# Two loops on the engines written out: the heads of a delta-rule stage and the experts of a first MoE

**Trace summary.** How to read it: one execution, slowest core, us unless ns; L and a number is a source line. 1 busy time by engine, 2 the same in 40 slices (tenths; PEclk the granted TensorE clock), 3 DMA queues, 4 the chain that set the end, 5 groups by cost and what they waited for, 6 DMA issues and landing times. The chain is left out here.

```text
span 1853.4 us, 31187 instructions
## 1 busy us (share of the span) xinstructions
PE 1673.4 (90%) x9564; PEld 1232.4 (66%) x9564; DVE 1179.4 (64%) x2682; ACT 902.5 (49%) x2397; POOL 605.2 (33%) x877
## 2 busy tenths in 40 slices
PE   3789999999998999999899899999869979996797
PEld 2467778776776877778687677877755545555575
DVE  5468677685876778587676768768245444443345
ACT  0565756656564665656566475665121113341121
POOL 1415435253442535344253433524010012220303
PEclk9999999999999999999999999999689987786898
DMA  2010010101101010010101101000011070000412
GB/s 70 9 36 15 26 40 7 34 15 28 39 4 38 7 34 16 26 39 7 36 7 34 20 22 39 7 16 15 3 41 43 25 300 31 1 1 1 145 55 91
DMA packets 120761, 66.00 MB, mean 36 GB/s; under 512 B 91393, under 2 KB 111745, under 8 KB 120449
## 3 DMA queue, kind: packets, MB, share of 16 engines
q1 hardware_dynamic: 119040, 59.56, 11.6%
q0 software_dynamic: 1536, 4.20, 0.7%
HBM read 46.16 MB, written 17.56 MB: 34 GB/s over the span
## 5 line engine op out<-in xcount | busy, mean ns | idle before, releaser
L856 DVE SCALAR_TENSOR_TENSOR dr_acc<-dr_raw,dr_wh,dr_acc 128x512 f32<-128x512 f32 x384 | 306.8, 813 | 68.0 <-ACT dr_acc L721 65.5
L1075 PE MATMUL dr_pp<-xnT,dr_wh 128*128 128x512 f32 x512 | 255.5, 635 | 22.6 <-issue 16.5
L1075 PEld LDWEIGHTS dr_pp<-xnT,dr_wh 128*128 128x128 f32 x512 | 97.4, 203 | 115.5 <-issue 101.5
L680 POOL TENSOR_TENSOR dr_dT<-dr_dT,cst 128x512 f32<-128x512 f32 x64 | 88.5, 1382 | 241.3 <-DVE dr_dT L890 241.3
L666 POOL TENSOR_TENSOR dr_gm<-cst,dr_hs 128x512 f32<-128x512 f32 x64 | 77.7, 1224 | 265.9 <-PE dr_pG L1115 139.0
L1150 PEld LDWEIGHTS dr_pI<-dr_Y,dr_nl 128*64 128x64 f32 (+1 forms) x1536 | 130.9, 161 | 34.8 <-issue 26.6
L1165 PEld LDWEIGHTS dr_pI<-dr_V,dr_X 128*64 128x64 f32 (+1 forms) x1536 | 130.0, 160 | 28.6 <-issue 23.6
L1150 PE MATMUL dr_pI<-dr_Y,dr_nl 128*64 128x64 f32 (+1 forms) x1536 | 139.9, 247 | 5.6 <-DMA dr_Y<-dr_blocks_y 4.0
L720 ACT ACTIVATE dr_raw<-dr_pp 128x512 f32<-128x512 f32 x128 | 76.3, 596 | 137.8 <-PE dr_pp L1075 130.8
L1165 PE MATMUL dr_pI<-dr_V,dr_X 128*64 128x64 f32 (+1 forms) x1536 | 139.5, 247 | 1.0 <-DVE dr_V L980 0.8
L1107 PE MATMUL dr_pp<-dr_wh,xnT 128*128 128x256 f32 x512 | 123.9, 385 | 14.6 <-ACT dr_acc L721 14.6
(11 more groups left out here) (260 smaller groups left out, 3629.1 us busy)
## 6 DMA issues: line engine op xcount, KB each, us to landing
dr_wh<-in_w_head SPq DMA_DIRECT2D x16, 776.0 KB, 4.5
ex_w<-in_moe SPq DMA_DIRECT2D x18, 608.0 KB, 12.2
dr_wo<-in_w_out SPq DMA_DIRECT2D x16, 256.0 KB, 4.6
dr_sorted_x<-ex_zero SPq DMA_DIRECT2D x1, 3968.0 KB, 26.7
dr_sorted_y<-so_xt SPq DMA_DIRECT2D x31, 128.0 KB, 1.7
m_w<-in_moe SPq DMA_DIRECT2D x8, 384.0 KB, 3.0
so_xt<-dr_sorted_x SPq DMA_DIRECT2D x3, 1024.0 KB, 9.5
dr_blocks_l<-dr_nl SPq DMA_DIRECT2D x128, 16.0 KB, 1.7
```

Of the source, the lines that this page charges most:

```text
L680: pool.tensor_tensor(d, d, over(k.c(C_LE), 1, U), ALU.mult).then_inc(s_am, 1)
L856: dve.scalar_tensor_tensor(acc[q][:], raw[q][:, w:w + S], wh[at.ps][:, col:col + 1], acc[q][:], ALU.mult, ALU.add).then_inc(done[q], 1)
L1075: mm = pe.matmul(flat(ps), wh[at.ps][:, w0:w0 + P], k.xnT[:, kt, b * S:(b + 1) * S], start=(kt == 0), stop=(kt == KT - 1))
```

**Old kernel.**

| what | value |
|---|---|
| median of 3 runs | 1854.66 us (1846.56 to 1856.06) |
| the profiled execution's own time | 1855.24 us |
| its span | 1853.4 us, 31187 instructions |
| busy, TensorE matmuls | 1673.4 us, 90% of the span |
| busy, VectorE | 1179.4 us, 64% |
| busy, ScalarE | 902.5 us, 49% |
| busy, GpSimd | 605.2 us, 33% |
| instruction queues q8 and q14 | 1.47 MB and 0.77 MB, 0.3% and 0.1% of 16 DMA engines |

**Reference program.**

```python
x = x + _L0_attn_ref(_layernorm(x), ...)   # 16 key heads, 32 value heads of 128, conv of 4 taps
x = x + _L0_ffn_ref(_layernorm(x), ...)    # 8 routed experts (+ 4 that pass x on), top 2
x = x + _L1_attn_ref(_layernorm(x), ...)
x = x + _L1_ffn_ref(_layernorm(x), ...)    # 16 routed experts, 2 shared

def step(St, inp):                         # the delta rule, for each head
    q_t, k_t, v_t, g_t, b_t = inp
    St = St * jnp.exp(g_t)[..., None, None]
    v_old = jnp.einsum('bhk,bhkv->bhv', k_t, St)
    delta = (v_t - v_old) * b_t[..., None]
    St = St + k_t[..., None] * delta[:, :, None, :]
    o = jnp.einsum('bhk,bhkv->bhv', q_t, St)
    return (St, o)

g = jnp.einsum('bsh,eih->bsei', x, gate_w)  # the first MoE
u = jnp.einsum('bsh,eih->bsei', x, up_w)
act = _silu(g) * u
expert_out = jnp.einsum('bsei,ehi->bseh', act, down_w)
out = jnp.einsum('bse,bseh->bsh', w_full[..., :n_routed], expert_out)
```

**Patch.** In the function that walks the windows of the delta stage, the loop of the engines is replaced by a Python loop, which writes all 15 full windows into each engine's program with constant semaphore values and addresses. In the first MoE the loops over pairs of experts, on the computing engines and for the weight loads, are written out in the same way. The order of the work and the buffers stay as they are.

```diff
             part(PRO, None, 0, "pro")
-            for s in range(2):
-                part(WINDOW, 0, s, "full")
-            with eng.Fori(1, HK // 2 - 1) as i:
-                for s in range(2):
-                    part(WINDOW, i, s, "full")
-            part(WINDOW, HK // 2 - 1, 0, "full")
+            for H in range(HK - 1):
+                part(WINDOW, H // 2, H % 2, "full")
             part(LAST, HK // 2 - 1, 1, "last")
...
         block = ctx.enter_context(nc.Block())
-        PAIRS = m.NE // 2
 
         def experts(eng, body):
-            with eng.Fori(0, PAIRS) as i:
-                for s in range(2):
-                    body(2 * i + s, i, s)
+            for e in range(m.NE):
+                body(e, e // 2, e % 2)
 
         @block.sync
         def _(sp):
             for s in range(2):
                 sp.dma_start(w[s][:], w_dram[s]).then_inc(s_w[s], 16)
             ahead(sp)
-            with sp.Fori(0, PAIRS - 1) as i:
-                for s in range(2):
-                    nxt, done = sp.snap(2 * i + (s + 2)), sp.snap(ND * (2 * i + s + 1))
-                    src = w_dram[bass.ds(nxt, 1)].rearrange("e p n -> (e p) n")
-                    sp.wait_ge(s_down, done)
-                    sp.dma_start(w[s][:], src).then_inc(s_w[s], 16)
+            for e in range(2, m.NE):
+                sp.wait_ge(s_down, ND * (e - 1))
+                sp.dma_start(w[e % 2][:], w_dram[e]).then_inc(s_w[e % 2], 16)
```

**After the run.** The edit saved 1.5% of the run time.

| what | before | after |
|---|---|---|
| median of 6 runs each | 1854.45 us (1846.56 to 1856.06) | 1823.97 us (1819.38 to 1829.52) |
| ratio | | 0.9846, 95% interval 0.9825 to 0.9867 |
| the profiled execution's own time | 1855.24 us | 1823.95 us |
| its span | 1853.4 us, 31187 instructions | 1822.1 us, 29135 instructions |
| busy, TensorE matmuls | 1673.4 us | 1664.9 us |

A forecast was written before the change was run, and what follows sets the result against it. TensorE was taken as the engine in front, busy for 90% of the delta stage. Saving 31.6 us there (about 28.6 us of jumps, the rest register work) and zero in the first MoE gave 1823 us, range 1815 to 1833.

The forecast's parts named there:

- Five jumps at about 5.7 us: Delta stage loop over two heads: removing its five jumps back, each a TensorE stop plus slow matmuls, saves about 28.6 us.
- All engines stop together, so nothing hides it: Delta stage, where the loop jumps back: all engines pause at once, so TensorE's stop of 3.50 us is not hidden.
- The rest, about 3 us, for register work: Delta stage's 12 looped windows: of 31.6 us saved, what is not the 28.6 us of jumps is register work before waits.
- Nothing in the MoE: First MoE: expert pairs follow each other without idle time on TensorE, so writing out its loop gains zero.
- The way to the other side: straight code fetched too late, with a stop in every head: Delta stage written out: stops like 5.7 us in each of 14 heads, 80 us, near 1906 us; slower given 0.03.

**Why the prediction was right.**

The forecast was 1823 us with a range from 1815 to 1833; the median is 1823.97 us. That the two agree within 1 us is in part luck, since the interval of the ratio alone is 8 us wide. The main cause of the 30.5 us: the loop over the heads jumped back five times over a body of two heads' windows, and at each jump TensorE stood still for 3.0 to 3.6 us and then lost some 2.5 us more at its slow clock. Written out, the twelve windows that had been looped, each counted from one head's gather to the next, take 926.14 us in place of 957.97, 31.83 us less. When five near jumps (a loop of two trips over a single wait that has long been met) were put into the same five places of the written-out kernel, it stayed so: 1155.33 - 228.07 = 927.26 us.

**Five jumps at about 5.7 us.** Right. With two jumps in place of five, by a loop body of four windows, the twelve windows took 940.73 us, 17.24 us less, which is 5.75 us for each jump saved. What TensorE waited for at the jumps of the kernel before (us in total, times, longest):

```profile
PE dr_pp L1075 <- issue: 16.5, 5, 3.6
```

In the kernel after, TensorE has no such wait before these matmuls. The two halves of that price are to be seen at the first jump of the kernel before, in stretches of its span (us, busy time and count of PE, PEld, DVE, ACT, POOL, then the granted clock, the DMA share and GB/s):

```profile
417.00:420.80 3.80, 0.39 (x4) 0.15 (x2) 0.97 (x2) 0.00 (x0) 0.00 (x0) 0.86 0.25 27
420.80:426.50 5.70, 5.61 (x7) 2.52 (x8) 0.70 (x2) 1.18 (x2) 2.04 (x2) 0.50 0.66 201
426.50:432.00 5.50, 5.50 (x25) 3.32 (x25) 4.31 (x6) 3.06 (x4) 1.56 (x1) 0.99 0.00 0
```

For 3.8 us TensorE does next to nothing, then it is busy for 5.7 us at a granted clock of 0.50, that is 1.2 of 2.4 GHz, and then at 0.99. At half speed 5.7 us hold 2.85 us of work, so as much is lost again (an estimate): 3.50 us of stop and 2.85 us of slow clock make 6.35 us, and that window was 83.76 - 77.43 = 6.33 us too long. Over the five jumps the granted clock in the five us or so behind the stop was 0.50, 0.50, 0.58, 0.65 and 0.52; worked out in the same way that is some 12.4 us, and with the 16.5 us of stops 28.9, where the five windows were 28.6 us too long.

The Trainium skill's page "TensorE: Matmul & The Clock Gate", in its Part 1, lists these two clocks as TensorE's idle and busy states and says that it falls to the lower one after an idle time. The rows agree: 0.50 behind the stop, and 1.00 where the same twelve matmuls follow without one (418.57 to 424.00 us of the kernel after).

**All engines stop together, so nothing hides it.** The forecast took the stops as common to all engines. This step was only half right, and it did not touch the sum. TensorE and VectorE each have a stop of their own, and the two overlap. With the delta stage's loop left on TensorE alone nothing was gained (1854.61 us, ratio 1.0014), and TensorE stood for 3.60 us although VectorE had not stopped. With TensorE alone written out a third was gained (1842.48 us): there VectorE's stops, 2.73 and 4.11 us at one jump, made TensorE wait later, and the five windows were 1.8 to 5.1 us too long. So the whole gain needs more than TensorE written out. VectorE was never written out or looped by itself, and whether ScalarE, GpSimd and the DMA queue could keep their loops was not tried.

**The rest, about 3 us, for register work.** Right in size. Looped windows without a jump last about 77.45 us and written-out ones 77.15, which shows the price of looped code, though not that register work alone makes it; 0.30 us for each of twelve make 3.6 us, and with 28.6 us for the five jumps 32.2, where 31.8 were measured.

**Nothing in the MoE.** Right. With the delta stage alone written out and the MoE looped the kernel took 1822.11 us, ratio 0.9845, against 0.9846 with both, and the MoE took 109.10 us looped and 109.10 written out.

**The way to the other side: straight code fetched too late, with a stop in every head.** It did not come about. Every written-out window from the second on lasts between 77.13 and 77.49 us, and the instruction queue q8, TensorE's, moved less, not more: 81 packets in place of 90.

Why a far jump stops an engine and a near one does not: the runs show that TensorE's instruction queue moves 4 packets of 16 KB in a window without a jump, and 6 in each of the five windows with a far jump over two heads' windows (7 where the body was four windows long). One of them falls within each of the five stops. Near jumps added none (4 packets in each of those windows, and 81 in the whole kernel with or without them). So the program at the target is brought in anew at a far jump, and TensorE stands still while its first packet comes; that it waits for just this packet is inferred from the time. The Trainium skill's page "Runtime: NRT & Kernel Launch", section "Instruction fetch mechanics", says that a taken branch whose target isn't in the current 2-page window forces a DMA fetch of the target page before execution can go on; the traces agree, with these packets and with 3.0 to 3.8 us of stop on TensorE at a far jump and 0.17 us at the first near one. The MoE's loop, two experts long, behaved like the near jumps. Where between these bodies the border lies was not measured.

**What to carry to other kernels.**

Look at the pace of a looped stage, one period after another, before counting busy shares: every second looped window here was 5 to 6 us too long, with idle time that the trace gives to "issue", and the number of jumps times that surplus was nearly the whole gain (28.6 of 31.83 us). Write out a loop, or make its body longer, when the body is large and the engines at the front lose time at the jump; leave a short loop that already runs without a gap. Write out the engine at the front and those that feed it together: here a loop left on TensorE alone kept the whole cost, and one left on the other four engines kept about two thirds of it by the medians.

**What the runs showed of the hardware that was not expected.**

Near jumps are almost free: five on each engine, each over a single wait, cost 927.26 - 926.14 = 1.1 us together, 0.2 us each.

Engines that jump far do not add up their stops: TensorE alone costs as much as all five engines (957.79 us for the twelve windows against 957.97), and the other four alone cost about half in the profiled execution (943.08 us, 16.9 more than with none), the shortest of ten; by the medians it is two thirds (1842.48 us against 1822.11 with none and 1852.76 with all).

VectorE stopped twice at each far jump when TensorE ran on, at the fourth one 2.73 us before the first instruction and 4.11 us before the second. This was in the kernel with TensorE alone written out. In the second stop the next head's weights (776 KB) were coming in (columns as in the stretches above):

```profile
888.00:891.00 3.00, 2.44 (x8) 0.89 (x7) 0.00 (x0) 0.76 (x2) 1.77 (x2) 1.00 0.87 328
```

The DMA engines were busy for 0.87 of that stretch. That the program had to queue behind the weights is likely. The other four jumps fit it: where the load went out 0.2 and 0.4 us after VectorE's first instruction, the second stop lasted 2.05 and 2.02 us, and where it went out 0.7 us before, 2.48 and 2.69 us, against 4.11 us where it went out 0.9 us before. But no run took the load away from the jump, so it stays open.

That the five windows with a jump of this kernel spread from 79.1 to 82.4 us has a second part, the granted clock. Behind the second and the fourth jump, whose windows are the longest, it fell, to 0.73 (582 to 588 us) and to 0.72:

```profile
897.00:903.00 6.00, 6.00 (x40) 4.74 (x41) 2.25 (x5) 3.12 (x12) 1.04 (x1) 0.72 0.01 3
```

Behind the other three it stayed at 1.00. Where the spread of some 6 us in the stage ahead of the loops comes from stays open.
